# Two graph layers over 64 graphs on one core: four pieces of VectorE, ScalarE and GpSimd work and two SyncE transfers put elsewhere in the loop

### Which function is being tuned?

```python
# layer 0
h = relu(layernorm(x))
q, k, v = h @ Wq.T + bq, h @ Wk.T + bk, h @ Wv.T + bv
w = adj * exp(q @ k.T)
x = x + (w / w.sum(axis=2, keepdims=True)) @ v
# layer 1
h = relu(layernorm(x))
A = adj + eye(N)
d = A.sum(-1) ** -0.5
L = A * d[:, None] * d[None, :]
x = x + L @ (h @ W + b)      # = x + d * (A @ (d*h)) @ W + (row sums of L) * b
```

### Which lines change?

- `sums_of_l` leaves its place between the two halves of the low parts of Z. It runs one step later, right behind the layer norm factors of x1 (`nb_1`), ahead of `h1_low(0)` and `add_bias(0)`.
- ScalarE's copy and row sums of the adjacency (`keep_adjacency`) move from before the high part of A to behind the two halves of `h1`, and `g_high(0)` moves behind it; the inverse roots of the row sums on GpSimd and `turn_dn` follow them.
- GpSimd computes `rs_1` between the two halves of the low parts of `ht_sum`, and its second half waits for `nb_1`.
- `transpose_adjacency` and `g_low(0)` stand later in VectorE's queue.
- The low part of the lower half of V is computed on GpSimd in place of VectorE; GpSimd's `z_sums_low_second` waits for the upper low part.
- SyncE issues the loads of `h_blocks`, `xb` and `x_in` ahead of the stores of `y` and the load of `adj_in`.

```diff
--- before.py
+++ after.py
@@ -171,6 +171,7 @@
         vk_ready = sems("vk_ready")
         g_done, g_hi_ready, g_lo_ready = sems("g_done"), sems("g_hi_ready"), sems("g_lo_ready")
         v_done, v_hi_ready, v_lo_ready = sems("v_done", 7), sems("v_hi_ready", 3), sems("v_lo_ready", 3)
+        v_lo_by_pool = sem("v_lo_by_pool")
         v_p1_ready, v_p5_ready, v_u2_ready, v_u3_ready = (
             sem("v_p1_ready"), sem("v_p5_ready"), sem("v_u2_ready"), sem("v_u3_ready"))
         v12_ready, v21_ready, v22_ready = sem("v12_ready"), sem("v21_ready"), sem("v22_ready")
@@ -259,14 +260,6 @@
                     sp.dma_start(h_dram.rearrange("(t p) d -> p t d", p=P), h[:]).then_inc(h_stored, 16)
                     if not older:
                         load_x(this)
-                if prev and older:
-                    for t in range(NT):
-                        sp.wait_ge(y_ready[t], this - 2)
-                        sp.dma_start(out[this - 3, t * P:(t + 1) * P, :], y[:, t, :]).then_inc(stored, 16)
-                if main and ahead:
-                    adj_next = adj_flat[bass.ds(sp.snap(this * (N * N)), N * N)]
-                    sp.wait_ge(rsum_ready, this)
-                    sp.dma_start(adj_in[:], adj_next.rearrange("(t p n) -> p t n", p=P, n=N)).then_inc(adj_loaded, 16)
                 if prev and ahead:
                     sp.wait_ge(h_stored, (this - 1) * 16)
                     if older:
@@ -276,6 +269,14 @@
                     load_xb(this)
                 if second and prev and older:
                     load_x(this)
+                if prev and older:
+                    for t in range(NT):
+                        sp.wait_ge(y_ready[t], this - 2)
+                        sp.dma_start(out[this - 3, t * P:(t + 1) * P, :], y[:, t, :]).then_inc(stored, 16)
+                if main and ahead:
+                    adj_next = adj_flat[bass.ds(sp.snap(this * (N * N)), N * N)]
+                    sp.wait_ge(rsum_ready, this)
+                    sp.dma_start(adj_in[:], adj_next.rearrange("(t p n) -> p t n", p=P, n=N)).then_inc(adj_loaded, 16)
                 if main:
                     sp.wait_ge(dn_turned_ready, this)
                     if prev:
@@ -388,7 +389,7 @@
 
             def z_sums_low_second(graph, this=None):
                 if this is not None:
-                    pool.wait_ge(v_lo_ready[2], this)
+                    pool.wait_ge(v_lo_ready[1], this)
                 pool.wait_ge(z_sum_hi_ready, 2 * graph)
                 pool.tensor_tensor(z_sum_lo[:, S3:S4 + 1], z_sum[:, S3:S4 + 1], z_sum_hi[:, S3:S4 + 1].bitcast(fp32),
                                    ALU.subtract).then_inc(z_sum_lo_by_pool, 1)
@@ -398,13 +399,17 @@
 
                     diagonal_ones(this - 1)
                     if main:
-                        ht_sums_low(this)
+                        ht_sums_low_half(this, 0)
+                        pool.wait_ge(ve_1_done, this - 1)
+                        pool.tensor_tensor(rs_1[:], ve_1[:], minus_half[:], ALU.pow).then_inc(rs_1_done, 1)
+                        pool.wait_ge(ln_1_ready, this - 1)
+                        ht_sums_low_half(this, 1)
+                    hat_low(this - 1, older)
+                    if main:
+                        pool.wait_ge(sd_ready, this - 1)
                         pool.wait_ge(d_ready, this - 1)
                         pool.wait_ge(dn_turned_ready, this - 1)
                         row_norms(this)
-                        pool.wait_ge(ve_1_done, this - 1)
-                        pool.tensor_tensor(rs_1[:], ve_1[:], minus_half[:], ALU.pow).then_inc(rs_1_done, 1)
-                    hat_low(this - 1, older)
                 if prev and not older:
                     ht_sums_low_half(this, 0)
                     pool.wait_ge(ve_1_done, this - 1)
@@ -445,6 +450,10 @@
                 if main and ahead:
                     pool.wait_ge(v_done[V3], this)
                     ht_sums(this + 1)
+                if main and prev and older:
+                    pool.wait_ge(v_hi_ready[2], this)
+                    pool.tensor_tensor(v_lo[:, 1, :, 0:HD], v[:, 1, :, 0:HD], v_hi[:, 1, :, 0:HD].bitcast(fp32),
+                                       ALU.subtract).then_inc(v_lo_by_pool, 1)
                 if second and main and (older or not prev):
                     x_power(this + 2)
                 if main and prev and older:
@@ -581,7 +590,8 @@
                 if main and prev:
                     if older:
                         ht_sums_high(this)
-                    keep_adjacency(this, True)
+                    else:
+                        keep_adjacency(this, True)
                 if prev and older:
                     act.wait_ge(z_done[1], this - 2)
                     hat_high(this - 1)
@@ -589,7 +599,7 @@
                     x1_squares(this)
                 if main and not prev:
                     act.wait_ge(u_ready, 1)
-                if main and (not prev or older):
+                if main and not prev:
                     g_high(0, this)
                 if prev:
 
@@ -601,6 +611,9 @@
                                        bias=nb_1[:, t:t + 1]).then_inc(h1_ready[t], 1)
                         if main and not older and t == 0:
                             keep_p1(this)
+                    if main and older:
+                        keep_adjacency(this, True)
+                        g_high(0, this)
                 if main:
                     if not prev or older:
                         keep_p1(this)
@@ -983,6 +996,7 @@
                     last_scale(0, this - 1)
                     last_variance(1, this - 1)
                     last_scale(1, this - 1)
+                    sums_of_l(this - 1, True)
                     upper_right_begin(this - 2, d)
                     h1_low(0, this - 1)
                     lower_end(this - 2, d)
@@ -1028,17 +1042,19 @@
                     dve.tensor_scalar(ve_1[:], x1_square[:], 1.0 / D, EPS, ALU.mult, ALU.add).then_inc(ve_1_done, 1)
                     dve.wait_ge(d_ready, this - 1)
                     dve.wait_ge(neg_mean_1_ready, this - 2)
-                    turn_dn(this, prev)
                     dve.wait_ge(rs_1_done, this - 1)
                     dve.tensor_tensor(sc_1[:], rs_1[:], d[:], ALU.mult).then_inc(sc_1_done, 1)
                     dve.wait_ge(sc_1_done, this - 1)
                     dve.tensor_tensor(nb_1[:], neg_mean_1[:], sc_1[:], ALU.mult).then_inc(ln_1_ready, 1)
+                    sums_of_l(this - 1, True)
+                    h1_low(0, this - 1)
+                    dve.wait_ge(sd_ready, this - 1)
+                    add_bias(0, this - 1)
                     transpose_adjacency(this, prev)
+                    h1_low(1, this - 1)
                     g_low(0, this)
-                    h1_low(0, this - 1)
-                    add_bias(0, this - 1)
                     value_u2(this)
-                    h1_low(1, this - 1)
+                    turn_dn(this, prev)
                 if main and not prev:
                     value_u2(this)
                     x_variance(this + 1)
@@ -1082,8 +1098,6 @@
                         x_mean(this + 2)
                 if prev and older:
                     z_low_first(this - 1)
-                    if main:
-                        sums_of_l(this, prev)
                     z_low_second(this - 1)
                 if prev and not main:
                     z_sums_low_first(this - 1)
@@ -1102,7 +1116,6 @@
                     p_low(this)
                     if prev and older:
                         value_low_upper(this)
-                        value_low_lower(this)
                         if second:
                             x_shift(this + 2)
                     if prev and not older:
@@ -1137,8 +1150,6 @@
                         x1_mean(this)
                         lower_end(this - 1, d)
                         upper_right_end(this - 1, d)
-                if main and prev and not older:
-                    sums_of_l(this, prev)
                 if prev and not main:
                     dve.wait_ge(stored, (this - 2) * (16 * NT))
                     first_parts(this - 1, dn)
@@ -1390,8 +1401,12 @@
                     pe.wait_ge(p_lo_ready[1], this)
                     if not prev:
                         pe.wait_ge(consts_ready, 2)
-                    for lower_part in v_lo_ready:
-                        pe.wait_ge(lower_part, this)
+                    pe.wait_ge(v_lo_ready[0], this)
+                    pe.wait_ge(v_lo_ready[1], this)
+                    if prev and older:
+                        pe.wait_ge(v_lo_by_pool, this - 2)
+                    else:
+                        pe.wait_ge(v_lo_ready[2], this)
                     pe.wait_ge(v12_ready, this)
                     pe.wait_ge(v21_ready, this)
                     pe.wait_ge(vk_ready[1], this)
```

### Where does the old version spend its time?

The page is one execution under the profiler, slowest core; times in us unless marked ns, Lnnn a source line. Parts: engine busy times, 40 slices in busy tenths (PEclk is TensorE's granted clock), DMA queues, the critical chain, the costliest instruction groups (busy, mean ns, idle before and its releaser), DMA issues. The chain is left out here.

```text
span 1871.1 us, 42042 instructions
## 1 busy us (share of the span) xinstructions
PE 1677.5 (90%) x13201; PEld 1623.8 (87%) x13201; DVE 1590.6 (85%) x3894; ACT 1240.0 (66%) x2890; POOL 1058.6 (57%) x1165
## 2 busy tenths in 40 slices
PE   8799899898898898999998988988988988988987
PEld 7788889898898898888888988988988988988987
DVE  7888888888888888888888888888888888888887
ACT  5566666766766666676676666666666666666663
POOL 4555655565556456556555555555555555564562
PEclk9899998999999999999999999999999999999998
DMA  5344353454453443543544544544544544534421
GB/s 172 84 117 125 96 129 104 111 133 107 107 131 104 114 126 95 129 117 104 129 111 110 129 110 112 129 111 111 129 108 113 128 107 105 133 101 117 132 69 48
DMA packets 495265, 212.68 MB, mean 114 GB/s; under 512 B 402576, under 2 KB 428688, under 8 KB 495248
## 3 DMA queue, kind: packets, MB, share of 16 engines
q1 hardware_dynamic: 493328, 210.89, 44.4%
q10 hardware_dynamic: 1920, 1.58, 0.3%
HBM read 146.28 MB, written 66.13 MB: 114 GB/s over the span
## 5 line engine op out<-in xcount | busy, mean ns | idle before, releaser
L330 POOL TENSOR_TENSOR xb<-xb,bv_row 128x512 f32<-128x512 f32 x128 | 163.7, 1300 | 406.5 <-DMA xb<-in_x_dram 392.6
L1158 PE MATMUL ps<-ht_hi,m_hi 128*128 128x256 f32 x1024 | 286.2, 279 | 2.8 <-issue 2.7
L1160 PE MATMUL ps<-ht_lo,m_hi 128*128 128x256 f32 x1024 | 288.4, 282 | 0.0
L1161 PE MATMUL ps<-ht_hi,m_lo 128*128 128x256 f32 x1024 | 287.5, 281 | 0.0
L1158 PE MATMUL ps<-w_hi,z_hi 128*128 128x256 f32 x384 | 125.4, 327 | 115.4 <-DVE z_lo L862 59.3
L898 DVE SCALAR_TENSOR_TENSOR late<-ps,d,late 128x256 f32<-128x256 f32 x504 | 219.5, 476 | 4.5 <-PE ps L1161 2.1
L1158 PE MATMUL ps<-v_hi,p_hi 128*128 128x258 f32 (+1 forms) x512 | 155.7, 304 | 64.1 <-DVE v_lo L801 54.6
L1158 PEld LDWEIGHTS ps<-w_hi,z_hi 128*128 128x128 f32 x384 | 75.1, 195 | 141.3 <-DVE z_lo L862 72.5
L1158 PEld LDWEIGHTS ps<-ht_hi,m_hi 128*128 128x128 f32 x1024 | 193.4, 189 | 3.2 <-issue 2.9
L529 ACT ACTIVATE unused_x<-x_in 128x512 f32<-128x512 f32 x128 | 79.7, 624 | 172.5 <-DMA x_in<-in_x_dram 172.5
L1161 PEld LDWEIGHTS ps<-ht_hi,m_lo 128*128 128x128 f32 x1024 | 193.5, 189 | 0.0
(11 more groups left out here) (195 smaller groups left out, 7051.9 us busy)
## 6 DMA issues: line engine op xcount, KB each, us to landing
x_in<-in_x_dram SPq DMA_DIRECT2D x64, 512.0 KB, 4.9
xb<-in_x_dram SPq DMA_DIRECT2D x64, 512.0 KB, 4.4
out_dram<-late SPq DMA_DIRECT2D x126, 256.0 KB, 2.2
h_scratch<-h SPq DMA_DIRECT2D x62, 512.0 KB, 2.8
h_blocks<-h_scratch SPq DMA_DIRECT2D x248, 128.0 KB, 3.9
adj_in<-in_adj_dram SPq DMA_DIRECT2D x64, 256.0 KB, 3.1
adj_blocks<-in_adj_dram SPq DMA_DIRECT2D x256, 64.0 KB, 2.5
dn_row<-dn_scratch SPq DMA_DIRECT2D x64, 128.0 KB, 2.9
```

The lines of the kernel that those rows point to most:

```text
L330: last = pool.tensor_tensor(xb[:, t, :], xb[:, t, :], bv_row[:], ALU.add)
L1158: pe.matmul(dst, a_hi[:, c, cols], b_hi[:, c, :], start=(first and c == 0), stop=False, skip_group_check=not first)
L1160: pe.matmul(dst, a_hi[:, c, cols], b_lo[:, c, :], start=False, stop=False, skip_group_check=not first)
L1161: end = pe.matmul(dst, a_lo[:, c, cols], b_hi[:, c, :], start=False, stop=(c == chunks - 1), skip_group_check=not first)
```

### How long did it take before?

| | before |
|---|---|
| median of 3 runs | 1873.71 us (1871.33 to 1873.95) |
| profiled execution: time / span | 1872.89 us / 1871.1 us |
| mean granted TensorE clock | 0.974 |
| TensorE matmul busy | 1677.5 us (90%) |
| VectorE busy | 1590.6 us (85%) |
| ScalarE busy | 1240.0 us (66%) |
| GpSimd busy | 1058.6 us (57%) |
| 16 DMA engines, hardware queue | 44.4% of the span |

### What was predicted before the run?

TensorE was taken to set the pace, standing three times a step behind the scores. About 1.9 us gained against some 0.5 us lost gave 1.4 us x 62 = 87 us off, 1787 us; predicted 1790 us, range 1755 to 1845.

### Faster or slower?

Faster: a run takes 4.3% less time than it did.

The kernel takes 1792.56 us (1791.22 to 1793.15, median of 4 runs) against 1873.83 us before (also of 4 runs): a ratio of 0.9571, 95% interval 0.9555 to 0.9587, 81.3 us less. The profiled execution spans 1789.4 us, at a mean granted clock of 0.994.

The account below looks back on a forecast made before the run.

Parts of the forecast that it names:

- The mechanism: TensorE stands three times a step behind the scores, 167.7 us in total; the change acts on all three waits.
- the loss early in the step: Early in the step, the fifth and sixth products of V were expected to wait some 0.5 us.
- the chain behind the scores: The sums of L, 2 x 0.82 us of VectorE, leave the place just ahead of the low part of Z.
- The tail: Up to the product P·V, which could start about 1.9 us earlier in its step.
- R2: On TensorE behind the low part of Z: then waits only for e, only about 0.4 us won.
- R4: On TensorE behind the second half of e: should start 0.7 to 1.1 us earlier.
- the second low part of Z: On VectorE ahead of R2: comes some 1.7 us sooner once the sums of L have left.
- V's lower low part: Ahead of P·V: moving it to GpSimd, which has time, takes 0.70 us off VectorE's queue.
- The chain: On ScalarE and VectorE, h1 to v_u2: could stop TensorE inside V 1.5 us or more, 1892 us; slower 0.08.
- sc_1: Tiny VectorE factor taking 1.24 us beside GpSimd: should shorten by about 1 us, repaying most of the early cost.
- The loads and stores: Earlier loads of x and later stores should cost nothing.
- both terms: Per step, about 1.9 us gained ahead of P·V and some 0.5 us waited inside V; net 1.4 us.

### Why was the prediction right, and which terms were off?

The kernel went from 1873.83 to 1792.56 us; 1790 us was predicted, from 1.4 us saved in each of 62 steps. The steps show 1.24 us: 1.99 us won and 0.75 us lost. The mechanism was right; the loss early in the step was sized too low.

**The main cause: the sums of L left the chain behind the scores.** In the kernel before, VectorE computed these sums (2 x 0.82 us) between the two low parts of Z, and TensorE stood for the second one, then for `e`, then for V's low part: 59.3 + 53.8 + 54.6 us. With the sums alone put back into the kernel after, it took 1858.27 us, 65.7 us more (and 8.8 us less than the kernel before on the same chip), and the waits on Z's low part and on `e` were 52.6 and 54.8 us again.

**The tail, predicted 1.9 us shorter, was 1.99 us shorter.** From VectorE's first low part of Z to the first matmul of P·V a step took 8.00 us before and 6.01 us after. The steps inside were near the forecast. Counted from that first low part of Z, R2 (a part of Z·W) began 0.33 us sooner (forecast 0.4), held by the first half of `e` at most; R4, which needs the second half of `e`, 1.27 us sooner (forecast 0.7 to 1.1), as `e` no longer stood behind a late high part of Z's sums. One detail was missed without harm: the second low part of Z came 1.28 us sooner and not 1.7, since it now waits for ScalarE's high part (32.3 us in 61 waits). That V's lower low part (0.70 us on VectorE) counts was right too: with it alone back on VectorE the kernel took 1830.02 us, 37.5 us more, and the tail was 0.72 us longer. With the sums in the old place the tail took 7.93 us although this piece stayed on GpSimd, since it then ran beside VectorE's `sd`, the last operation of the sums, which grew from 0.18 to 1.09 us.

**The cost early in the step, predicted as a wait of 0.5 us for the fifth and sixth products of V, was too low.** TensorE waits 35.4 us on the kept product `v_p` and 36.9 us on `v_u`, which VectorE forms with it, 1.2 us a step, and the rest of the step is 0.75 us longer. The chain was named rightly (layer norm of x1, adjacency, high part of G, kept product), but a term of it was wrong: the sums were taken over at 0.82 us each from their old place. In the new place they take 1.51 us each. The timeline of the kernel after shows it (start us, us, instruction, first VectorE, then GpSimd, then ScalarE):

```profile
826.49 1.61 DVE L957 CUSTOM_DVE_ANT_0 unused_a<-adj_kept,dn_row,dn_wide 128x256 f32<-128x256 f32 x1
...
828.04 1.50 DVE L957 CUSTOM_DVE_ANT_0 unused_a<-adj_kept,dn_row,dn_wide 128x256 f32<-128x256 f32 x1
...
829.58 0.16 DVE L962 TENSOR_TENSOR sd<-s_sum,dn_wide 128x2 f32<-128x2 f32 x1
```

```profile
826.52 1.30 POOL L350 TENSOR_TENSOR ht_sum_lo<-ht_sum,ht_sum_hi 128x512 fp32r<-128x512 f32 x1 [0.68 <-DVE nb L1048]
827.77 1.48 POOL L369 TENSOR_TENSOR hat_lo<-adjt,hat_hi 128x512 fp32r<-128x512 f32 x1
```

```profile
829.84 0.42 ACT L562 ACTIVATE adj_kept<-adj_in 128x256 f32<-128x256 f32 x1 [0.42 <-DVE sd L962]
...
831.36 0.38 ACT L507 ACTIVATE v_p<-ps 128x258 f32<-128x258 f32 x1
```

GpSimd subtracts two tiles in SBUF at the same time, twice, and each half of the sums ends only 0.3 us behind one of these. GpSimd pays too: its second piece takes 1.48 us where it took 1.30 in the kernel before. `sd` comes late, ScalarE's adjacency copy waits 0.42 us for it, and `v_p` and `v_u` follow. With GpSimd's two pieces moved off the sums the kernel took 1747.07 us: 0.48 us for each half, no wait on `v_p`, 23.8 us on `v_u`, and the rest of the step back at 20.30 us. So the overlap cost 0.74 us a step, about as much as the change lost by this count. It is not the only cost of the early part: the wait on `v_u`, 0.4 us a step, stays without it, and TensorE still reaches R1, the first part of Z·W, 0.67 us later than in the kernel before. Which part of that is ScalarE's adjacency copy was not measured alone. The Trainium skill, "SBUF — State Buffer", section "Who interferes with whom", says that a VectorE instruction with two SBUF inputs contends with a GpSimd instruction that reads SBUF, and that "issue order, not op shape, decides who blocks". The traces agree with the first: 0.48 us alone, 1.51 us beside a GpSimd piece of 1.30 us or more. The second can't be read from them: the first half of the sums is shown to begin 0.03 us ahead of GpSimd's piece, the second 0.27 us behind the next piece, and both are slow.

**The same effect was in the prediction with the other sign.** `sc_1`, two numbers a row, took 1.24 us beside GpSimd and was forecast to shorten by about 1 us; it took 0.16 us, because GpSimd now waits for it. The layer norm factors come 1.5 us sooner behind `ve_1` (919.97 + 1.24 + 0.2 us against 918.35 before, 826.44 against 824.89 after). The overlap also left a place: VectorE's `v<-v_u,v_p`, beside which GpSimd's sum for `xb` ran before and no longer runs, fell from 0.87 to 0.48 us. What was missed is that the GpSimd work that stepped aside for `sc_1` then landed on the next two-input operations, the sums.

**The loads and stores were forecast to cost nothing, and in their new order they do.** With the stores of y put back in front the kernel took 1794.3 us, no different. The order is still no free choice: with the load of `adj_in` in front as well it took 2081.0 us, because that load waits for row sums that now come behind `h1`.

**The clock was left out of the prediction, which did little harm.** The granted clock rose from 0.974 to 0.994. In the kernel before, 76 of the windows of 1 us between 200 and 1700 us were granted less than full clock, most of them 0.50 (1.2 of 2.4 GHz), behind steps' stalls; in the kernel after none. TensorE's busy time fell by 16.7 us with the same count of matmuls. With the stalls of the kernel before filled by spare matmuls the low stretches vanished and the time fell by 0.19% (4 us). In the profiled execution of the kernel before, the 26 of 53 steps with such a stretch took 28.50 us and the others 28.20, about 8 us in all. So some 4 to 8 us of the 81.3 are the clock's and belong to no term of the prediction. It is so little because the slow matmuls lay mostly in front of waits that ended no sooner for a faster TensorE: the tail took 8.04 us with a slow stretch in the step and 8.00 us without one. The Trainium skill, "TensorE: Matmul & The Clock Gate", section "What's actually happening", puts it as "the default state is throttled, and activity releases the throttle"; the filled kernel agrees, at a clock of 0.994 with only spare matmuls added.

**That the net came so close is in part luck.** By TensorE's own count both terms were too small: it reached R1 1.41 us later in its step, not 0.5, and got from there to P·V 2.66 us sooner, not 1.9. The two errors offset each other, as the chain on VectorE and ScalarE lost only 0.75 us, and what TensorE lost beyond that, it would have spent waiting behind the scores; this reading rests on the step times alone. By VectorE's count the gain of the tail was off by 0.1 us a step and the loss by 0.25 us. The range of 1755 to 1845 us held with room. About 4 us of the gain lie outside the 62 steps and were not followed up.

### What carries over to other kernels?

Look for work whose result nobody needs yet in the chain that the pacing engine waits for at each stage's end: 1.64 us of sums between two low parts held up three waits, and moving them into the next step was worth about 66 of 81 us. Before moving a two-input SBUF operation of VectorE, look at what GpSimd does at the new time: take its duration without GpSimd (0.48 us) and with it (1.51 us) as two different prices, and arrange GpSimd's queue around it. When work moves later, look through the in-order queues for a wait on it that stands in front of loads (2081 us with the load of `adj_in` left where it was).

### What was not expected of the hardware?

- Two numbers a row can cost VectorE as much as a tile: `sc_1` took 1.24 us and `sd` 1.09 us beside a GpSimd subtraction, 0.16 to 0.18 us otherwise.
- A half of the sums of L takes 0.48 us alone; the mean of 0.82 us of the kernel before already held some overlap with GpSimd (0.95 us for the half that begins 0.14 us behind one of GpSimd's sums of blocks).
- 76 windows of 1 us below full TensorE clock were worth 4 to 8 us of 1870, since they lay mostly in front of other waits.
